# Convolution stage of a MetaFormer layer: the product with W_gat behind the next convolution, features behind the norm, other taps on TensorE

### What does this kernel compute?

```python
lepe = conv(v, dw_w, padding 2, feature_group_count=C) + dw_b   # 5 x 5 taps
out = (attention + lepe) @ Wo + bo
x = x + out                                  # x2 in the kernel
t = layernorm(x)                             # x_norm, turned to tT
h = (t @ W_gat).reshape(M, HEADS, NUM_EXPERTS)
a_src = (h * att_src).sum(-1)
a_dst = (h * att_dst).sum(-1)
```

### Which lines change?

TensorE makes the W_gat product of group g-1 behind the convolution of group g+1 and no longer ahead of it; from the second on it waits for the features of the group before, which free `h_ps`. VectorE makes the features of g-1 behind the norm of g, no longer between the statistics and the taps. The stores of the nodes get semaphores of their own, and the features wait for the store that last used their buffer. TensorE's taps are now the middle one and the ten with a column offset of 2; VectorE has the other 14.

```diff
-    PE_TAPS = [17] + [q for q in range(14, TAPS) if q != 17]
-    DVE_TAPS = [2] + [q for q in range(14) if q != 2]
+    PE_TAPS = [12] + [q for q in range(TAPS) if q % 5 in (0, 4)]
+    DVE_TAPS = [2] + [q for q in range(TAPS) if q != 2 and q not in PE_TAPS]
...
+        nodes_stored = [s.sem(f"nodes_stored{i}") for i in range(2)]
...
             def store_nodes(g, par):
                 act.wait_ge(node_ok, g + 1)
-                act.dma_start(node_v[g], node[par][:, :, :]).then_inc(stored[par], 16)
+                act.dma_start(node_v[g], node[par][:, :, :]).then_inc(nodes_stored[par], 16)
...
                 last.then_inc(turn_done, 1)
+
+            def heads(g, par, first):
                 pe.wait_ge(tT_ok, 2 * g + 2)
+                if not first:
+                    pe.wait_ge(node_ok, g)
                 for t in range(TG):
                     for k in range(CC):
                         last = pe.matmul(h_ps[:, t, :], tT[par][:, k, t * P:(t + 1) * P], w_gat[:, k, :],
...
                 if not first:
                     turn(g - 1, 1 - par)
                 conv(g + 1, i + par, 1 - par)
+                if not first:
+                    heads(g - 1, 1 - par, isinstance(g, int) and g == 1)
...
+            for k in range(2):
+                dve.sem_inc(nodes_stored[k], 16)
...
-            def features(g, par):
+            def features(g, i, par):
+                dve.wait_ge(nodes_stored[par], 16 * i + 16)
                 dve.wait_ge(h_done, g + 1)
...
-                    dve.wait_ge(stored[par], 48 * i)
+                    dve.wait_ge(stored[par], 32 * i)
...
                 dve.sem_inc(stats_ok, 1)
-                if not first:
-                    features(g - 1, 1 - par)
                 end_mix(g + 1, 1 - par)
...
                 last.then_inc(norm_ok, 1)
+                if not first:
+                    features(g - 1, i - 1 + par, 1 - par)
```

More of the change, by code:

```diff
@@ L949, in _ @@
             for par in range(2):
-                act.wait_ge(stored[par], 48 * NG // 2)
+                act.wait_ge(stored[par], 32 * NG // 2)
+                act.wait_ge(nodes_stored[par], 16 + 16 * NG // 2)
         @block.tensor
@@ L999, in _, with close @@
             conv(0, 0, 0)
-            pairs(pe, one, lambda: turn(NG - 1, 1))
+            def close():
+                turn(NG - 1, 1)
+                heads(NG - 1, 1, False)
+            pairs(pe, one, close)
         @block.vector
@@ L1088, in close @@
                 step.start, step.n = MIX + NG * PER - FEATURES, 0
-                features(NG - 1, 1)
+                features(NG - 1, NG // 2 - 1, 1)
             pairs(dve, one, close)
```

### Where does the old version spend its time?

How to read it: one execution, slowest core, us unless ns; L and a number is a source line. 1 busy time by engine, 2 the same in 40 slices (tenths; PEclk the granted TensorE clock), 3 DMA queues, 4 the chain that set the end, 5 groups by cost and what they waited for, 6 DMA issues and landing times. The chain is left out here.

```text
span 5674.5 us, 135250 instructions
## 1 busy us (share of the span) xinstructions
PE 4995.6 (88%) x44780; PEld 4157.5 (73%) x44780; DVE 4998.2 (88%) x10188; ACT 3326.1 (59%) x6416; POOL 1067.3 (19%) x1351
## 2 busy tenths in 40 slices
PE   6857999999999999999999989996899997788880
PEld 4536888888888888888888866664788885555570
DVE  6867999999999999999999989997699875777758
ACT  4437999999999999999999930000222221111110
POOL 0001121020201212102021111110000006788700
PEclk9978999999999999999999999998999998898995
DMA  4433122122231222312322112223211112111129
GB/s 135 138 126 82 61 92 78 68 95 66 79 90 66 86 78 76 93 64 76 90 77 75 69 53 93 93 93 96 93 48 46 48 59 77 23 20 23 20 84 347
DMA packets 337774, 464.85 MB, mean 82 GB/s; under 512 B 137744, under 2 KB 262336, under 8 KB 318432
## 3 DMA queue, kind: packets, MB, share of 16 engines
q1 hardware_dynamic: 275520, 384.95, 20.6%
q0 software_dynamic: 26304, 40.53, 3.7%
q10 hardware_dynamic: 35808, 37.59, 1.9%
HBM read 339.35 MB, written 123.62 MB: 82 GB/s over the span
## 5 line engine op out<-in xcount | busy, mean ns | idle before, releaser
L677 PE MATMUL att_turn<-att_ident,att_prob 128*128 128x128 f32 x10368 | 1782.4, 281 | 87.6 <-DVE att_pair L769 87.5
L753 DVE CUSTOM_DVE_ANT_0 att_prob<-att_score,att_mask 128x768 f32<-128x768 f32 x1728 | 1633.9, 946 | 81.0 <-PE att_score L664 35.4
L709 ACT ACTIVATE att_prob<-att_prob,att_neg_max 128x768 f32<-128x768 f32 x1728 | 1632.7, 945 | 81.8 <-DVE att_neg_max L762 59.8
L720 ACT ACTIVATE att_pair<-att_turn 128x384 f16<-128x384 f32 (+1 forms) x3456 | 1520.9, 497 | 28.4 <-PE att_turn L677 27.1
L769 DVE SCALAR_TENSOR_TENSOR att_pair<-att_turn,att_pair 128x384 f16<-128x384 f32 x2688 | 1399.9, 550 | 17.4 <-ACT att_pair L720 8.3
L677 PEld LDWEIGHTS att_turn<-att_ident,att_prob 128*128 128x128 f32 x10368 | 1158.4, 141 | 346.4 <-DVE att_pair L769 133.3
L646 PE MATMUL att_out_ps<-att_v,att_pair 128*128 128x65 f16 x16128 | 894.0, 193 | 21.5 <-POOL att_v L607 21.5
L664 PE MATMUL att_score<-att_k,att_q 128*128 128x512 f16 (+1 forms) x3456 | 851.0, 328 | 48.3 <-DMA att_k<-scr_k_parts 41.5
L646 PEld LDWEIGHTS att_out_ps<-att_v,att_pair 128*128 128x128 f16 x16128 | 825.3, 97 | 50.2 <-POOL att_v L607 21.7
L1469 ACT ACTIVATE gat_hidden<-gat_h_ps,gat_b 128x256 f32<-128x256 f32 x576 | 241.7, 471 | 992.6 <-PE gat_h_ps L1526 992.5
L640 PE MATMUL att_out_ps<-att_v_whole,att_pair 128*128 128x33 f32 x4608 | 580.2, 264 | 0.0
(11 more groups left out here) (233 smaller groups left out, 4590.8 us busy)
## 6 DMA issues: line engine op xcount, KB each, us to landing
att_mask<-in_mask SPq DMA_DIRECT2D x144, 1152.0 KB, 5.1
scr_y<-gat_y SPq DMA_DIRECT2D x144, 256.0 KB
gat_list_space<-scr_y SPq DMA_DIRECT2D x36, 1024.0 KB, 12.3
att_q<-scr_q_parts SPq DMA_DIRECT2D x384, 48.0 KB
att_k<-scr_k_parts SPq DMA_DIRECT2D x64, 288.0 KB
mix_win<-scr_v_pad SPq DMA_DIRECT2D x25, 576.0 KB, 4.1
mix_att<-scr_att_rows SPq DMA_DIRECT2D x25, 384.0 KB, 3.3
qkv_x_in<-in_x POOLq DMA_DIRECT2D x24, 384.0 KB, 5.9
```

Of the source, the lines that this page charges most:

```text
L677: last = pe.transpose(turn_ps[tj % T_RING][:, t * P:(t + 1) * P], prob[tb][:, t, tj * P:(tj + 1) * P], ident[:, :])
L709: act.activation(span, span, ACT.Exp, bias=neg_max[b % 2][:, t:t + 1], scale=-1.0)\
L720: act.activation(part[:, :], turn_ps[tj % T_RING][:, :GT], ACT.Identity, scale=P_SCALE)\
L753: dve.tensor_tensor_reduce(out=prob[b][:, t, part * KC:(part + 1) * KC], in0=score_ps[k % 2][:, :KC], in1=mask[t][:, part * KC:(part + 1) ...
```

### How long did it take before?

| what | value |
|---|---|
| time, median of 3 runs | 5673.72 us |
| profiled execution: its time, its span | 5676.09 us, 5674.5 us |
| mean granted TensorE clock, share of full speed | 0.95 |
| TensorE matmul busy over the span | 4995.6 us, 88% |
| VectorE busy over the span | 4998.2 us, 88% |
| x2 additions (L1071), one for each group | 24, from 3365.0 to 3913.5 us |
| taps on VectorE (L1021) | 650 operations, 378.9 us |
| taps on TensorE (L962) | 1100 matmul records, 389.9 us |

### What did the forecast say?

TensorE and VectorE pace each other in the convolution stage; after the change VectorE sets the period. 5673.7 - 16 (its wait) + 3.5 (wider taps) gives about 5661 us; predicted 5660 us, 5644 to 5669 in 8 cases of 10.

### Did it help?

Run time stayed within half a per cent, down by 0.45%.

| what | before | after |
|---|---|---|
| time, median | 5673.72 us | 5649.72 us (5641.82 to 5653.98, 5 runs) |
| ratio to before, 95% interval | | 0.9955 [0.9944, 0.9967] |
| profiled execution: its time, its span | 5676.09, 5674.5 us | 5643.58, 5641.9 us |
| blocks of 22 taps that meet GpSimd's addition, in the profiled execution: stretched / all | 22 / 22 | 9 / 22 |

The kernel is faster by 24 us, 11 us more than the forecast sum of 5661 us, and inside the range of the forecast. The profiled execution of the changed kernel is 6 us faster than its median, so 9 of 22 is the count of one of its faster executions. In the two profiled executions all of it lies in the convolution stage: from the first yT to the last (25 of them) it takes 570.8 us before (3360.55 to 3931.31) and 539.4 us after (3358.41 to 3897.80), 31.4 us of the 32.6 us between the spans.

What follows compares the result with a forecast made beforehand.

Steps and rivals of the forecast that it cites:

- TensorE's cycle falls below VectorE's: Convolution stage: without its waits for yT and ScalarE's copy, TensorE's cycle could fall from 24.03 to about 22 us.
- a convolution slowed by the longer idle time before yT: Way to a slower kernel: lower clock puts TensorE's cycle about 0.7 us past 24.03 us, 5690 us; slower had chance 0.07.
- VectorE's wait is what is gained, 0.7 us in 23 groups: Convolution stage: VectorE's 0.85 us wait before yT, less a 0.15 us hand-over, is saved in each group, 16 us.
- Moving the features changes the order of VectorE's work, not its amount: VectorE in the convolution stage: the moved features neither add nor save work, so its own need stays about 23.2 us.
- will stretch another one: VectorE's first taps: GpSimd's 2.04 us addition, behind the 368-column form's 746 ns, stretches another tap instead; no 1.4 us saving.
- The swap of taps: VectorE's taps: ten wider operations, 96 columns more a group, cost at most 0.15 us each group, 3 to 4 us altogether.

### Why was the prediction right, and where its sum was short?

**The cause.** Two things made the kernel 24 us faster. The new order of TensorE's work let VectorE set the period of a group; with GpSimd's addition made to stop VectorE in every group the changed kernel took 5660.60 us, so this part is worth 12 to 13 us. The rest, some 11 us, comes from VectorE being stopped less often: in the new order GpSimd's addition starts later in the row of 22 taps that VectorE makes without a pause between the statistics and yT, and there it is often shut out and waits itself. That it starts later because the features, 0.8 us of work, no longer stand between the statistics and the taps is argued: no run moved the features alone. In the profiled executions the addition lengthened 22 of 22 rows of taps before and 9 of 22 after, by 1.55 us each. With the addition started after 10 taps, so that it lengthened none, the kernel took 5630.97 us; with the addition after 4 taps, where it lengthened every row, it took the 5660.60 us.

**TensorE's cycle falls below VectorE's: right.** The forecast put TensorE's own work at 22 us of a period of 24.03 us and took both of its waits away. In the changed kernel TensorE waits for VectorE, 29.0 us in 16 groups, and VectorE hardly for TensorE, 3.4 us where it was 12.8. The clock did not do what the forecast feared, a convolution slowed by the longer idle time before yT: the first half of a convolution fell from 8.71 to 7.00 us, since it now starts at a granted clock of 1.00 and no longer at 0.50. But the low clock came back at another place: behind a wait of 2.43 us for yT the product with Wo ran at 0.50 and took 5.49 us in place of 2.86. TensorE had room for this, since VectorE set the period.

**VectorE's wait is what is gained, 0.7 us in 23 groups: right in size.** With the addition stopping VectorE in every group the period was 23.18 us in one of the two groups of the loop and 23.71 us in the other (23.44 on average against 24.03): 0.6 us a group, 14 us. The forecast of 16 less 3.5 us for wider taps was 5661 us; that run took 5660.60 us. That they agree to 0.4 us is partly luck, as the times of that run spread over 5.4 us.

**"Moving the features changes the order of VectorE's work, not its amount", and the addition "will stretch another one": this step failed.** Here the order decided how long VectorE's work takes. Before, the features stood between the statistics and the taps, the addition came 1.9 to 2.4 us into the row of taps in 20 of 22 groups, 2.8 and 3.2 us in the others, and a tap then took 2.15 us. In the changed kernel it came 2.7 to 4.3 us into the row; at 3.10 us it still stopped VectorE and at 3.11 us it did not. The forecast had rightly read the mean of 746 ns of the 368-column taps as the mark of the addition, but took the loss as fixed: 1.55 us in every group. These are the 11 us that its sum lacked.

**The swap of taps: right for VectorE's blocks by itself, not for the whole.** With the swap alone the kernel took 5672.44 us, ratio 1.000 [0.9991, 1.001], and all 22 rows of taps stayed at 13.1 us; the long mean went over to the 376-column form. With the new order and the old taps it took 5654.77 us and 18 rows were long, against 9 with the new taps: the swap shuts the addition out about a tap earlier. Six of the 18 additions came 3.15 to 3.30 us into the row, where the new taps shut them out; the rest of the difference lies in when the additions came. The 5 us between this run and the whole change are not shown by the times, as the two intervals overlap (0.9960 to 0.9981 and 0.9944 to 0.9967), and each count is that of one execution.

**Why the stops cost nothing before.** In the kernel before, the last two rows of taps meet no addition, and the trace has the answer already:

```profile
3893.35 11.50 DVE L1021 SCALAR_TENSOR_TENSOR mix_acc<-mix_win,mix_taps,mix_acc 128x376 f32<-128x376 f32 x22
3907.28 1.02 DVE L1042 TENSOR_TENSOR mix_yT<-mix_conv,mix_acc 128x384 f32<-128x384 f32 x2 [2.42 <-PE mix_conv L966]
...
3917.15 11.50 DVE L1021 SCALAR_TENSOR_TENSOR mix_acc<-mix_win,mix_taps,mix_acc 128x376 f32<-128x376 f32 x22
3931.31 1.02 DVE L1042 TENSOR_TENSOR mix_yT<-mix_conv,mix_acc 128x384 f32<-128x384 f32 x2 [2.66 <-PE mix_conv L966]
```

VectorE was 1.55 us faster there and waited 1.55 us longer for the convolution; the period stayed 24.03 us. Only the new order of TensorE made the stops worth anything.

**What stays open.** Why the addition can no longer stop a tap behind the seventh (new taps) or the eighth (old taps) is not shown. When VectorE waited once in the row for its own tenth tap, and the addition came after 11 taps, it stopped VectorE again in every row and the kernel took 5666.86 us; so here a wait ended what kept it out. Nor is it shown how many rows are long in a usual execution of the changed kernel: its times spread over 12 us, but the 23 times of the kernel before that were taken beside the experiments spread over 10 us, and only one execution was traced.

### What carries over to other kernels?

When a change makes another engine the one that sets the period, go through what slows that engine and cost nothing so far: a stretched operation in its rows is then on the path, and a reordering can lengthen or shorten it (here 1.55 us a row, in 22 rows before and 9 after). An operation form with a mean far above its neighbours of nearly the same size, as 746 ns beside 598 ns here, can be the mark of a collision; look for which other engine's operation lies beside the one long instance. Where a GpSimd operation falls into a long row of VectorE operations, it is worth trying to set by hand the place at which it starts: here, 5.40 us into the row, it waited itself (7.86 us in place of 2.10), and 2.28 us into it, it stopped VectorE for 1.55 us; between the two lay 29.6 us. And a low clock that a change removes from one operation can come back in another, as the 0.50 of the convolution did in the product with Wo: look at the granted clock behind every wait that the change makes longer.

### What did the runs show of the hardware?

A GpSimd addition with both inputs in SBUF and a row of VectorE operations with two SBUF inputs each held each other up: either one tap took 2.15 us in place of 0.6 us while the addition took 1.8 to 2.3 us, or the 22 taps ran on in 11.60 us, 0.53 us each, and the addition took 7.9 to 10.1 us. So one side waited each time: the tap for 1.55 us, or the addition until 1.66 us behind the row's last tap. Early in a row, up to 3.10 us into it in the changed kernel, the addition got in ahead of the next tap; from 3.11 us on it stayed out until the row ended, for up to 16 taps. With one wait of VectorE for its own tenth tap in the row, an addition that came at 6.06 us got in again (13.28 us a row; 11.72 us with that wait where no addition came), where without the wait one at 5.40 us had stayed out. No run shows why.

TensorE's granted clock was 0.50 of full speed from 3517.0 to 3520.0 us, in a product that followed 2.43 us of waiting for yT, and 1.00 in the convolution behind it, from 3520.8 us on.
